# Moving tables and weights to multiples of 256 bytes in a Mamba-2 and sparse feed-forward block

### Which function is being tuned?

```python
mod = (silu(c) @ wmod).reshape(1, 6, 1, -1)          # sa, ca, ga, sb, cb, gb
h = layernorm(x) * (1 + ca) + sa                     # x: 2048 tokens x 512
zxbcdt = h @ in_proj_w.T                             # 2320 columns: z 1024, x 1024, B 128, C 128, dt 16
xBC = silu(conv(xBC)); dt = softplus(dt + dt_bias)   # conv of 4 taps along the tokens
y = scan_by_chunks(x, dt, A, B, C) + x * D_skip      # state-space scan, 16 heads of 64
y = rmsnorm(y * silu(z)) * norm_w
x = x + ga * (y @ out_proj_w.T)                      # 1024 -> 512
h = layernorm(x) * (1 + cb) + sb
g = silu(h @ w_gate) * (h @ w_up)                    # 512 -> 2048, 2 of each 4 kept
x = x + gb * (keep_2_of_4(g) @ w_down)
```

### What was edited?

The places of buffers in on-chip memory change. A filler `edge` ahead of the mixer's buffers rounds the top of memory down to a multiple of 256 bytes, so `wo_l`, `wo_h`, `seg_rows` and `seg_cols`, each a whole number of 256 bytes, start on multiples. Three small buffers (96 bytes together) go ahead of `ident`, `upto`, `after` and `ones`. `win_h` had rows of 2336 elements (9,344 bytes, 36.5 times 256) for each of its four `kt`; it becomes 2304 elements (9,216 bytes, 36 times 256), and the 32 columns of dt get a place behind it, in the same 37,376 bytes. The first piece of weights is then rounded by two ScalarE instructions instead of one. No matmul is added or left out.

```diff
+LINE = 256
...
+        sb("edge", [P, nc.sbuf_top % LINE // 4])
         self.wo_l = sb("wo_l", [P, CT, D], F32R)
...
+        eps = sb("eps", [P, TT])
+        neghalf = sb("neghalf", [P, TT])
+        modcol = sb("modcol", [P, 4, KT])
         ident = sb("ident", [P, P])
         upto = sb("upto", [P, P])
         after = sb("after", [P, P])
         ones = sb("ones", [P, P])
-        eps = sb("eps", [P, TT])
-        neghalf = sb("neghalf", [P, TT])
         modrow = sb("modrow", [P, 6, D])
-        modcol = sb("modcol", [P, 4, KT])
...
-        win_h = sb("win_h", [P, KT, DIN + NH], F32R)
+        win_high = sb("win_h", [P, KT * (DIN - NH) + KT * 2 * NH], F32R)
+        win_h = win_high[:, 0:KT * (DIN - NH)].rearrange("p (k c) -> p k c", k=KT)
+        win_dt = win_high[:, KT * (DIN - NH):].rearrange("p (k c) -> p k c", k=KT)
...
-                        dve.tensor_tensor(win_h[:, :, DIN:DIN + NH], raw[:, 0, :, WP - NH:WP],
-                                          win_h[:, :, DIN - NH:DIN], ALU.subtract)
+                        dve.tensor_tensor(win_dt[:, :, NH:2 * NH], raw[:, 0, :, WP - NH:WP], win_dt[:, :, 0:NH],
+                                          ALU.subtract)
...
-                    act.activation(win_h[:, :, piece(i)], raw[:, i % RAW, :, :], ACT.Copy)\
+                    cols = kept(i)
+                    if i == 0:
+                        act.activation(win_dt[:, :, 0:NH], raw[:, 0, :, WP - NH:WP], ACT.Copy)
+                    act.activation(win_h[:, :, cols], raw[:, i % RAW, :, 0:cols.stop - cols.start], ACT.Copy)\
                        .then_inc(sem("win_high"), 1)
...
-                            pe.matmul(acc_bank[0], win_h[:, kt, DIN + NH - P:DIN + NH], high, start=(kt == 0), stop=False)
-                            last = pe.matmul(acc_bank[0], win_h[:, kt, DIN + NH - P:DIN + NH], low, start=False, stop=(kt == KT - 1))
+                            end = KT * (DIN - NH) + (kt + 1) * 2 * NH
+                            with_dt = win_high[:, end - P:end]
+                            pe.matmul(acc_bank[0], with_dt, high, start=(kt == 0), stop=False)
+                            last = pe.matmul(acc_bank[0], with_dt, low, start=False, stop=(kt == KT - 1))
```

### What did one profiled run look like?

How to read it: one execution, slowest core, us unless ns; L and a number is a source line. 1 busy time by engine, 2 the same in 40 slices (tenths; PEclk the granted TensorE clock), 3 DMA queues, 4 the chain that set the end, 5 groups by cost and what they waited for, 6 DMA issues and landing times.

```text
span 1079.7 us, 14913 instructions
## 1 busy us (share of the span) xinstructions
PE 1018.9 (94%) x4885; PEld 806.0 (75%) x4885; DVE 735.7 (68%) x1142; ACT 434.5 (40%) x793; POOL 125.6 (12%) x178
## 2 busy tenths in 40 slices
PE   5989999997899999999688999999999999999998
PEld 3757888885577767766477888888888888888886
DVE  5955949593677887787446667476774748757466
ACT  3443525364556765675233323232232332323221
POOL 1100040000244334324100000000000000000000
PEclk8999999998899999999889999999999999999999
DMA  7761443225233443344660103020352501202001
GB/s 247 225 194 49 136 158 107 58 69 187 97 134 117 144 165 124 127 162 137 234 215 18 61 0 117 0 81 36 97 175 78 194 0 39 78 0 97 0 1 79
DMA packets 74767, 114.26 MB, mean 106 GB/s; under 512 B 5104, under 2 KB 46064, under 8 KB 74736
## 3 DMA queue, kind: packets, MB, share of 16 engines
q1 hardware_dynamic: 66176, 88.71, 25.0%
q0 software_dynamic: 8560, 25.17, 6.9%
HBM read 78.20 MB, written 35.65 MB: 105 GB/s over the span
## 4 chain that ended last, share of the span: by engine, by line
PE 48%; DVE 2%; ACT 0%; issue 0%; DVEq 0%; ACTq 0%
PE ps L89 16%; PE ps L91 16%; PE ps L90 16%; DVE hs_l L1614 0%; DVE hid L1609 0%; ACT hs_h L1550 0%; DVE hid L1632 0%; DVE gu_l L1564 0%; DVE top L1587 0%; DVE first L1589 0%; DVE low L1588 0%; ACT gu_h L1526 0%; DVE both L1592 0%; DVE acc L1622 0%; ACT mag L1531 0%
## 5 line engine op out<-in xcount | busy, mean ns | idle before, releaser
L89 PE MATMUL ps<-gT_h,gu_h 128*128 128x512 f32 x512 | 201.0, 393 | 10.3 <-DVE gu_l L1564 6.8
L90 PE MATMUL ps<-gT_l,gu_h 128*128 128x512 f32 x512 | 200.4, 392 | 0.0
L91 PE MATMUL ps<-gT_h,gu_l 128*128 128x512 f32 x512 | 200.4, 391 | 0.0
L1632 DVE TENSOR_TENSOR hid<-sg,ps 128x512 f32<-128x512 f32 x64 | 43.9, 687 | 143.8 <-PE ps L91 95.6
L89 PEld LDWEIGHTS ps<-gT_h,gu_h 128*128 128x128 f32 x512 | 97.0, 189 | 31.2 <-issue 7.1
L89 PE MATMUL ps<-hT_h,win_h 128*128 128x512 f32 (+1 forms) x288 | 117.4, 408 | 0.1
L91 PE MATMUL ps<-hT_h,win_l 128*128 128x512 f32 (+1 forms) x288 | 114.3, 397 | 0.0
L90 PE MATMUL ps<-hT_l,win_h 128*128 128x512 f32 (+1 forms) x288 | 114.0, 396 | 0.0
L90 PEld LDWEIGHTS ps<-gT_l,gu_h 128*128 128x128 f32 x512 | 97.0, 189 | 20.3
L91 PEld LDWEIGHTS ps<-gT_h,gu_l 128*128 128x128 f32 x512 | 96.8, 189 | 20.3
L1550 ACT ACTIVATE hs_h<-hid 128x512 fp32r<-128x512 f32 x64 | 39.6, 630 | 169.1 <-DVE hid L1609 92.9
(11 more groups left out here) (205 smaller groups left out, 1751.9 us busy)
## 6 DMA issues: line engine op xcount, KB each, us to landing
xz_scratch<-stage SPq DMA_DIRECT2D x72, 256.0 KB, 2.3
ffn_raw<-w_gu SPq DMA_DIRECT2D x32, 512.0 KB, 3.2
xz<-xz_scratch SPq DMA_DIRECT2D x16, 640.0 KB, 4.7
xz<-xz_scratch SPq DMA_DIRECT2D x16, 512.0 KB, 3.6
ffn_raw<-w_down SPq DMA_DIRECT2D x16, 512.0 KB, 4.1
win_raw<-w_in SPq DMA_DIRECT2D x8, 580.0 KB, 5.8
wm<-w_mod POOLq DMA_DIRECT2D x4, 1024.0 KB, 6.6
xres<-x SPq DMA_DIRECT2D x16, 256.0 KB, 3.0
```

The costliest lines, as they stand in the source:

```text
L89: pe.matmul(out, lh, rh, start=(start and i == 0), stop=False)
L90: pe.matmul(out, lh, rl, start=False, stop=False)
L91: last = pe.matmul(out, ll, rh, start=False, stop=(stop and i == n - 1))
L1632: dve.tensor_tensor(hid[:, j, :], sg[:, j % 2, :], up_bank[j % 2], ALU.mult)\
```

### How fast was the old version?

| | us |
|---|---|
| time, median of 3 runs (lowest, highest) | 1080.87 (1079.68, 1081.03) |
| the profiled execution, its own time | 1081.31 |
| its span in the profile | 1079.7 |
| TensorE busy with matmuls | 1018.9 |
| VectorE busy | 735.7 |
| ScalarE busy | 434.5 |
| TensorE busy between 120 and 200 us (in-projection) | 80.00 of 80 |
| TensorE busy between 300 and 400 us (scan) | 96.73 of 100 |
| TensorE busy between 600 and 1000 us (feed-forward) | 400.00 of 400 |

### Faster or slower?

New time over old: 0.997, so close to no change.

The kernel with the change takes 1077.88 us, the median of 10 runs (1076.20 to 1079.13), against 1081.05 us (10 runs, 1079.68 to 1081.74) for the kernel before, measured beside it. The ratio is 0.997, with a 95% interval from 0.996 to 0.998: 3.2 us, or 0.3%, faster.

The account below looks back on a forecast made before the run. The prediction took TensorE to bound the kernel in every stage the change touches, so matmul start-to-start distance counts. The sum was 1080.9 - 2.5 - 1 - 1.5 + 1.2 + 0.2, about 1077.3 us, range 1073.0 to 1081.2.

Parts of the forecast that it names:

- The cause, buffers off multiples of 256 bytes: In the in-projection and scan, operands straddling 256 bytes were the candidate for matmuls starting 232 to 233.5 ns apart, against 227.
- both large terms of the sum: The in-projection's gain of 1.5 us, and the scan's 2.5 and 1 us less 1.2 us back into waits.
- The in-projection was to give 1.5 us: In-projection: 864 matmuls with 5 ns too much, at most 4.5 us, of which a third, 1.5 us, was expected.
- The argument for a small share: In-projection: only the odd `kt` of `win_h` lie off a multiple, yet the even ones are as slow; hence a third.
- The most that the prediction allowed, 4.5 us: In-projection: upper limit of the gain, from 864 matmuls with 5 ns too much each.
- 2.5 from the out-projection: Scan: the 384 out-projection matmuls give back 6.5 ns each, 2.5 us, if the place is the cause.
- 1 from table products and transposes: Scan: the 64 table products and some 400 transposes give perhaps 1 us more.
- less 1.2 to waits: Scan: some 1 to 1.5 us of its gain goes back into waits for VectorE, 1.2 us in the sum.
- The second ScalarE instruction for the first piece of weights: At the start: it adds a few tenths of a microsecond, 0.2 us in the sum.
- The way to the other side: First two stages: ScalarE and VectorE in the same memory cause the excess; nothing won, 1081.1 us; chance of within 0.2%: 0.38.

### Why the prediction came out right

The time was forecast as 1077.3 us and measured as 1077.9. The cause, buffers off multiples of 256 bytes, was right. But both large terms of the sum were mis-sized: the in-projection gave twice its term and the scan gave nothing. The errors cancelled, and that the sum came out so close is luck.

**The in-projection was to give 1.5 us and gave 2.9; it is nearly the whole gain.** From the first matmul that reads `win_l` to the last it took 232.5 us before and 229.6 after. With the new layout of `win_h` alone the kernel took 1078.25 us, 0.3% less than the kernel before beside it, with an in-projection of 229.7 us. With all the rest of the change alone it took 1081.90 us, no difference that can be measured. The argument for a small share was that only the odd rows of `win_h` were off a multiple while the even rows were as slow. The observation was nearly true: in tiles without transposes the matmuls of the even rows took 231 ns from start to start and those of the odd rows 234. The conclusion was not: with the odd rows moved, even and odd matmuls alike went to 226.7 ns. So a misplaced row costs the rows beside it as well; by what mechanism, the runs do not show. Shifting the whole of `win_h` by 128 bytes, with the new row length kept, brought the loss back and more, 233.3 ns a matmul and 1082.34 us, although the loads of `win_l` were on multiples throughout. The most that the prediction allowed, 4.5 us, counted 5 ns for each of the 864 matmuls. But the first block, a quarter of them, took 71.1 us before and after, and in the other blocks some matmuls after each group of transposes are slow again (below).

The Trainium skill, "TensorE: Matmul & The Clock Gate", section "Back-to-back issue gap", says that in a stream of weight loads and matmuls the spacing is set by both. The trace agrees: the moving operand of the in-projection stayed where it was, and moving the stationary one alone changed the spacing, 232 to 226.9 ns. The page's figure for such a stream at 512 columns, about 131 ns, is not what these matmuls show; they are at 226.7 at best, and the measurement decides.

**The scan was to give 2.3 us (2.5 from the out-projection, 1 from table products and transposes, less 1.2 to waits) and gave nothing.** The prediction took TensorE, busy for 97% of the time there, as what sets the scan's time, and this step failed. The first 18 of a chunk's 24 out-projection matmuls did become faster, 228.2 ns instead of 233.5. The six others, behind a group of transposes, took 1.48 us before and after. And from the first chunk's `state` product to the last's the scan took 236.7 us before and 236.8 after. The transposes between the 18 and the six wait for VectorE's new state, and that wait grew from 2.5 to 3.9 us between 300 and 500 us. The prediction had named waits for VectorE and put them at 1.2 of 3.5 us; they took all that TensorE saved. With VectorE's folding additions cut to 16 of 128 columns, which leaves the mean square incomplete, the wait for the state is gone. Then the same move of the buffers made a chunk 0.1 us shorter: from the third chunk to the sixteenth the scan took 204.2 against 205.5 us, one execution each. Neither of these two kernels has a shorter scan than the 204.2 us of the kernel before; a wait of 8.3 us for ScalarE between 300 and 500 us came in place of the one that went. Some 400 transposes gained nothing, at 109 ns from one to the next before and after. What the table products gained was not measured by itself.

**The rest.** The second ScalarE instruction for the first piece of weights, put at 0.2 us, cost nothing that shows: the in-projection starts at 20.8 us before and after. Another 0.6 us of the profiled difference lies between in-projection and scan, 12.5 us before and 11.9 after, and it is one wait of TensorE for the transfer of `xz`, 1.7 us before and 1.1 after. The kernel with the new `win_h` alone, the one with the rest alone, and the one with all buffers on their old places and the additions cut short have waits of 1.1 to 1.3 us and 12.0 to 12.2 us there. So the 0.6 us are a long wait in the one profiled execution of the kernel before, and are not shown to come from the change.

**The way to the other side** was that ScalarE and VectorE, busier in the first two stages, caused the excess. Their busy time is the same within 0.4 us before and after, and the excess went with the place, so this falls.

### What carries over to other kernels?

Where TensorE is the limit, compare the start-to-start distance of matmuls of one shape between stages; a stage that is 2 to 3% slower than another may have an operand off a multiple of 256 bytes, and a row length that is no multiple puts some rows off even when the buffer starts on one. For the weights, only multiples of 256 bytes and places 128 bytes behind one were tried here. Do not decide by which single matmuls are slow, since one badly placed load slows its neighbours; move the buffer and look at the stage. A stage in which TensorE is busy for 97% of the time can still be paced by another engine, and a faster matmul ahead of a wait for that engine is worth nothing while the wait stays. And compare a stage between executions only where the granted clock is the same: the first chunk of the scan took 14.4 to 14.8 us in executions with a granted clock of 1.00 from 10 to 20 us behind the scan's start, and 15.9 to 16.1 us in those with 0.83, whatever the places of the buffers.

### What did the runs show of the hardware that was not expected?

The pace repeats from tile to tile. In undisturbed tiles after the change every matmul starts 226 or 227 ns after the last, 2.72 us for the 12 of a tile. With the whole of `win_h` 128 bytes off, every stretch of three takes 700 ns, and the matmul whose load is on a multiple is as slow as the two others. With two rows of four off, a tile takes 2.79 us, its single matmuls start 224 to 241 ns after the last, and no tile keeps the faster pace.

And a disturbance lingers: after a group of transposes, with all buffers on multiples, the next matmuls are at (156.44 - 154.35) / 9 = 232 ns, as slow as before the change. The timeline of the kernel after:

```profile
153.68 0.60 PE L832 MATMUL ps<-ident,dtT 128*128 128x128 f32 x4
...
154.35 0.40 PE L91 MATMUL ps<-hT_l,win_h 128*128 x1
...
156.44 0.39 PE L91 MATMUL ps<-hT_l,win_h 128*128 x1
```

In the tiles that no transposes interrupt they are back at 226.7 ns; between 100 and 200 us it took two to nine slow matmuls. Why transposes and misplaced loads have the same after-effect was not tried. A moving operand off its multiple costs about the same, with a stationary operand on one: the out-projection had 233.5 ns before and 228.8 ns when the mixer's buffers were moved without the change to `win_h`.
